# A fused two-layer language-model tower: loads and order of the fill changed, routing of the experts in two parts

## The edit

Four things. (1) ScalarE's queue issues the three first-attention weights without waiting for the first gathered rows (`rows0`). (2) In the fill, operations are reordered on VectorE, GpSimd, TensorE and ScalarE, and one wait of `projections` is left out for t = 2. (3) The one-hot rows, ranks and places of the first BE = 14 tiles are computed inside causal steps B + 2 and B + 3 (one `idle(4)` goes); the last two tiles follow after the last logits. For this the tables move to other parts of `v_all`. (4) The rest of the routing is rewritten: a prefix sum over experts in three additions, both token terms in one product of 46 columns, and fewer `idle` matmuls.

```diff
-        act.wait_ge(s["rows0"], 16)
         act.dma_start(wqT, rows(dr["L0_attn_wqT"], KD)).then_inc(s["w0_in"], 16)
...
# GpSimd, step_0
+            second_roots(1)
             rstd("a1", 0, 2, 1e-5)
-            second_roots(1)
# TensorE, projections
-                pe.wait_ge(s["a_done"], min(t + 2, B))
+                if t > 2:
+                    pe.wait_ge(s["a_done"], min(t + 2, B))
# TensorE, step_0
+            normed_T(1)
             rows_T(2)
-            normed_T(1)
# ScalarE, step_0
             attention_rows_out(1)
-            expert_scale(1)
             attention_exp(1, b6)
             attention_values(1)
+            expert_scale(1)
             maxima_values_out(0)
+            normed_T_out(1)
             rows_T_out(2)
-            normed_T_out(1)
# VectorE, step_0
             attention_max(1, b6)
+            values_ri(1)
             row_maxima(0)
-            values_ri(1)
+            attended(1, b6)
+            second_stats(1)
             embedding_normed(2, None)
...
-            attended(1, b6)
-            second_stats(1)
+            second_normed(1)
             embedded(3)
             attention_normed(2)
-            second_normed(1)
# VectorE, step_ab (block_output(u) is the addition that makes x3, before at the end of the step)
             if i == 1:
                 embedded(4)
+                values_ri(3)
+                block_output(0)
...
# TensorE, causal steps
+        def first_ranks():
+            pe.wait_ge(s["r_dve"], R_FIRST_HOT)
+            pe.matmul(b0[:, 0:BE * E], before[:], r_hot_b[:, 0:BE, :].rearrange("p b e -> p (b e)"), start=True,
+                      stop=False, skip_group_check=True)
+            for d in range(1, BE):
+                pe.matmul(b0[:, d * E:BE * E], ones_b[:], r_hot_b[:, 0:BE - d, :].rearrange("p b e -> p (b e)"),
+                          start=False, stop=d == BE - 1, skip_group_check=True)
+            for x in range(BE):
+                ins = pe.matmul(b3[:, 0:3 * E], ones_b[:], r_hot_b[:, x, :].unsqueeze(1).to_broadcast([P, 3, E]),
+                                start=x == 0, stop=False, skip_group_check=True)
+            ins.then_inc(s["r_pe"], 1)
...
             if u is not None:
                 evicted_T(u, i)
+            if i == B + 2:
+                first_ranks()
...
-            if i == B + 2:
-                idle(4, b7)
...
# TensorE, routing: before idle(8), 1 + 15 + 16 products, idle(32), 32 products of 23 columns
+        idle(7, b7)
         pe.wait_ge(s["e_lgs"], B)
+        pe.wait_ge(s["r_dve"], R_LAST_HOT)
+        pe.matmul(b3[:, 0:2 * E], before[:], r_hot_b[:, BE:B, :].rearrange("p b e -> p (b e)"), start=False, stop=False,
                   skip_group_check=True)
...
+        idle(16, b7)
+        pe.wait_ge(s["r_hots"], 2)
+        for x in range(B):
+            ins = pe.matmul(b2[:, 0:2 * NJ], r_hot_c[:, x, :], r_token[:, x, :], start=x == 0, stop=x == B - 1)
         ins.then_inc(s["r_pe"], 1)
# VectorE, step_d
+            if i == B + 2:
+                dve.wait_ge(s["h_PV"], B - 1)
+                dve.wait_ge(s["w1_in"], 16 * 8)
+                for x in r_sum:
+                    chain(dve.memset(x, 0.0))
+                hot_of(0, BE)
+            if i == B + 3:
+                dve.wait_ge(s["h_PV"], B)
+                places_of(0, BE // 2)
...
+            if i == B + 3:
+                places_of(BE // 2, BE)
...
+            if i == B + 2:
+                dve.wait_ge(s["r_pe"], 1)
+                ranks_of(0, BE, b0[:, 0:BE * E])
# VectorE, routing
         dve.wait_ge(s["e_lgs"], B)
+        hot_of(BE, B)
+        dve.wait_ge(s["r_pe"], 2)
+        chain(dve.tensor_tensor(r_cmp, b3[:, 2 * E:3 * E].unsqueeze(2).to_broadcast([P, E, B]),
                                 c_("tiles").unsqueeze(1).to_broadcast([P, E, B]), ALU.is_gt))
+        chain(dve.tensor_reduce(r_sum[0][:, 4:4 + E], r_cmp, AX.X, ALU.add))
+        for k, (x, y) in enumerate(((0, 1), (1, 2), (2, 1))):
+            chain(dve.tensor_tensor(r_sum[y][:, 4:4 + E], r_sum[x][:, 4:4 + E], r_sum[x][:, 4 - 2 ** k:4 + E - 2 ** k],
+                                    ALU.add))
+        ranks_of(BE, B, b3[:, 0:2 * E])
+        places_of(BE, B)
+        chain(dve.tensor_tensor(r_tmp, r_hot, r_base.unsqueeze(1).to_broadcast([P, B, E]), ALU.mult))
+        chain(dve.tensor_reduce(r_slot, r_tmp, AX.X, ALU.add))
+        chain(dve.tensor_tensor(r_a, r_slot, r_over, ALU.add))
...
         chain(dve.tensor_copy(r_id, b2[:, 0:NJ]))
+        chain(dve.tensor_tensor(r_id, b2[:, NJ:2 * NJ], r_id, ALU.add))
```

More of the change, by code:

```diff
@@ L231, in program @@
     es_sum = es[:, 4:6, :]
-    free = [0]
+    free = [H * P]
+    BE = B - 2
     def table(shape, dt=F32):
@@ L247, in program @@
     r_max = table((1, B))[:, 0, :]
-    r_n = table((1, E))[:, 0, :]
-    r_ci = table((1, E))[:, 0, :]
-    r_base = table((1, E))[:, 0, :]
     r_slot = table((1, B))[:, 0, :]
@@ L254, in program @@
     r_b_i = table((1, B), I32)[:, 0, :]
+    r_over = table((1, B))[:, 0, :]
     r_a = table((1, B))[:, 0, :]
     r_b = table((1, B))[:, 0, :]
+    r_sum = [table((1, 4 + E))[:, 0, :] for _ in range(3)]
+    r_ci = r_sum[1][:, 4:4 + E]
+    r_base = r_sum[1][:, 3:3 + E]
     r_cmp = table((E, B))
@@ L263, in program @@
     r_hot_a = table((B, NJ))
-    r_token = [table((B, NJ), BF16) for _ in range(2)]
-    r_hot_c = table((B, P), BF16)
+    r_token = table((B, 2 * NJ), BF16)
+    r_hot_c = v_all[:, 0:B * P // 2].bitcast(BF16).rearrange("p (b t) -> p b t", b=B)
     sg = v_all[:, 0:I]
@@ L284, in program @@
     out = dr["out"]
+    R_FIRST_HOT = 3 + 6
+    R_LAST_HOT = R_FIRST_HOT + 7 + 2 + 6
     block = ctx.enter_context(nc.Block())
@@ L1123, in _ @@
             step_d(i)
-        idle(8, b7)
+        idle(7, b7)
         pe.wait_ge(s["e_lgs"], B)
-        pe.wait_ge(s["r_dve"], 6)
-        hot = r_hot_b
-        pe.matmul(b0[:, 0:B * E], before[:], hot.rearrange("p b e -> p (b e)"), start=True, stop=False,
+        pe.wait_ge(s["r_dve"], R_LAST_HOT)
+        pe.matmul(b3[:, 0:2 * E], before[:], r_hot_b[:, BE:B, :].rearrange("p b e -> p (b e)"), start=False, stop=False,
                   skip_group_check=True)
[L1132 to L1144, removed]
+        pe.matmul(b3[:, E:3 * E], ones_b[:], r_hot_b[:, BE, :].unsqueeze(1).to_broadcast([P, 2, E]), start=False,
+                  stop=False, skip_group_check=True)
+        pe.matmul(b3[:, 2 * E:3 * E], ones_b[:], r_hot_b[:, BE + 1, :], start=False, stop=True,
+                  skip_group_check=True).then_inc(s["r_pe"], 1)
+        idle(16, b7)
+        pe.wait_ge(s["r_hots"], 2)
+        for x in range(B):
+            ins = pe.matmul(b2[:, 0:2 * NJ], r_hot_c[:, x, :], r_token[:, x, :], start=x == 0, stop=x == B - 1)
         ins.then_inc(s["r_pe"], 1)
@@ L1679, in attended, with block_output @@
             dve.tensor_tensor(h[:, z, :], bank[:, 0:D], h[:, z, :], ALU.add).then_inc(s["a_done"], 1)
+        def block_output(u):
+            dve.wait_ge(s["b_Wo"], u + 1)
+            dve.wait_ge(s["b_xb"], u + 1)
+            if due(u - 1):
+                dve.wait_ge(s["n2_ag"], u - 1)
+                dve.wait_ge(s["c_T"], u - 1)
+            dve.tensor_tensor(x3[u % 2], b5[:, D:2 * D], xb[u % 3], ALU.add).then_inc(s["b_x3"], 1)
         def step_0():
@@ L1766, in step_ab @@
                 value_weights()
-            if z is not None and i > 0:
+            if z is not None and i > 1:
                 values_ri(z)
@@ L1779, in step_ab @@
                 rotations(2, b4)
[L1780 to L1786, removed]
+            if u is not None and i != 1:
+                block_output(u)
             if z is not None and i > 0:
@@ L1872, in step_d3, with chain, c_, hot_of @@
             keys_out(2, b7)
+        done = [0]
+        def chain(ins):
+            done[0] += 1
+            ins.then_inc(s["r_dve"], 1)
+            dve.wait_ge(s["r_dve"], done[0])
+        def c_(name):
+            lo, n = CST[name]
+            return cst[:, lo:lo + n]
+        def hot_of(lo, hi):
+            n = hi - lo
+            top = r_max[:, lo:hi]
+            tmp = r_tmp[:, lo:hi, :]
+            chain(dve.tensor_reduce(top, LG[:, lo:hi, :], AX.X, ALU.max))
+            chain(dve.tensor_tensor(tmp, LG[:, lo:hi, :], top.unsqueeze(2).to_broadcast([P, n, E]), ALU.is_ge))
+            chain(dve.tensor_tensor(tmp, tmp, c_("rank").unsqueeze(1).to_broadcast([P, n, E]), ALU.mult))
+            chain(dve.tensor_reduce(top, tmp, AX.X, ALU.max))
+            chain(dve.tensor_tensor(r_hot[:, lo:hi, :], tmp, top.unsqueeze(2).to_broadcast([P, n, E]), ALU.is_equal))
+            chain(dve.tensor_copy(r_hot_b[:, lo:hi, :], r_hot[:, lo:hi, :]))
+        def ranks_of(lo, hi, ps):
+            tmp = r_tmp[:, lo:hi, :]
+            chain(dve.tensor_tensor(tmp, ps.rearrange("p (b e) -> p b e", e=E), r_hot[:, lo:hi, :], ALU.mult))
+            chain(dve.tensor_reduce(r_slot[:, lo:hi], tmp, AX.X, ALU.add))
```

(33 more changed lines are left out.)

## The program it belongs to

```python
h = word_emb[ids] + pos_emb + type_emb[types]; h = layernorm(h) * gamma + beta
h = h + L0_attn(layernorm(h))    # scores from x@wq, x@wk over one tile; values from softmax(wv)
h = h + L0_ffn(layernorm(h))     # 16-head latent attention, then 8 experts, all weighted by a gate
h = h + L1_attn(layernorm(h))    # 16-head causal attention with rotary positions
# L1_ffn on x = layernorm(h): one expert for each token
logits = x @ router_w.T
expert = argmax(logits, axis=-1)                 # 8 experts
y = (silu(x @ gate_w[e].T) * (x @ up_w[e].T)) @ down_w[e].T     # e: the token's expert
h = h + y
```

## Where the time went without the edit

| | |
|---|---|
| runs (us) | 756.26, 755.78, 761.6 (median 756.26) |
| profiled execution, its own time | 755.73 us |
| its span in the profile | 754.0 us |
| granted TensorE clock, mean | 0.982 |
| busy: TensorE / VectorE / GpSimd / ScalarE | 92% / 55% / 46% / 36% |
| share of the chain that ended last: PE / DVE / ACT / POOL / issue / DMA | 82 / 5 / 3 / 3 / 3 / 2% |

### Its profile

One profiled execution on the slowest core, in us unless ns is written; L12 is line 12 of the kernel. 1 busy time (PEld: TensorE's weight loads), 2 busy tenths in 40 slices (PEclk: granted clock), 3 DMA queues, 4 the chain that ended last, 5 costly groups with the idle time before them and its releaser, 6 DMA issues.

```text
span 754.0 us, 16567 instructions
## 1 busy us (share of the span) xinstructions
PE 696.3 (92%) x5983; PEld 477.1 (63%) x5984; DVE 417.3 (55%) x912; ACT 271.9 (36%) x571; POOL 348.4 (46%) x590
## 2 busy tenths in 40 slices
PE   3877999999999999988999999989889999999992
PEld 1555666666666666555766677765457777777771
DVE  2565777777777776565676686663612222222220
ACT  1432444444444444334545555652011111111110
POOL 4635566677555554334544444432024444444431
PEclk9988999999999999999999999999999999999997
DMA  7600000000000000000440377500111111111110
GB/s 192 191 9 9 8 10 8 10 9 14 4 3 1 2 3 1 3 1 1 130 145 16 110 222 220 204 30 30 52 36 45 43 50 43 43 51 42 36 40 7
DMA packets 28053, 39.09 MB, mean 52 GB/s; under 512 B 5645, under 2 KB 21134, under 8 KB 27984
## 3 DMA queue, kind: packets, MB, share of 16 engines
q1 hardware_dynamic: 23088, 27.14, 11.6%
q0 software_dynamic: 4080, 10.23, 4.7%
q10 hardware_dynamic: 816, 0.79, 0.4%
HBM read 31.72 MB, written 7.21 MB: 52 GB/s over the span
## 4 chain that ended last, share of the span: by engine, by line
PE 82%; DVE 5%; ACT 3%; POOL 3%; issue 3%; DMA 2%; SPq 0%; ACTq 0%; POOLq 0%; DVEq 0%
PE PS L678 32%; PE PS L1153 15%; PE PS L1168 8%; PE PS L953 5%; PE PS L672 4%; PE PS L774 2%; PE PS L825 2%; POOL v_all L580 2%; PE PS L959 2%; PE PS L1000 2%; PE PS L863 2%; PE PS L1184 2%; PE PS L730 1%; PE PS L768 1%; PE PS L689 1%
## 5 line engine op out<-in xcount | busy, mean ns | idle before, releaser
L678 PE MATMUL PS<-W 128*128 128x512 f32 (+3 forms) x840 | 232.7, 422 | 12.6 <-DMA W<-in_L_attn_wvT 10.3
L678 PEld LDWEIGHTS PS<-W 128*128 128x128 f32 x840 | 134.0, 197 | 77.0 <-issue 44.8
L1153 PE MATMUL PS<-W,late 128*128 x368 | 116.5, 460 | 1.8 <-DVE late L2014 1.8
L1206 ACT ACTIVATE W<-PS 128x256 f32<-128x256 f32 (+1 forms) x178 | 64.7, 382 | 105.3 <-PE PS L672 48.3
L1153 PEld LDWEIGHTS PS<-W,late 128*128 128x128 f32 x368 | 68.0, 190 | 32.9 <-issue 2.3
L434 POOL TENSOR_SCALAR rs<-mv 128x1 f32<-128x1 f32 x80 | 18.5, 232 | 112.5 <-DVE mv L1509 111.0
L631 POOL DMA_INDIRECT out<-v_all,si x23 | 23.2, 1011 | 80.2 <-DVE v_all L1991 80.2
L452 POOL TENSOR_TENSOR rs<-rs,neghalf 128x1 f32<-128x1 f32 x96 | 54.7, 570 | 8.0
L2006 DVE TENSOR_TENSOR v_all<-PS,v_all 128x704 f32<-128x704 f32 x23 | 20.5, 892 | 57.6 <-PE PS L1153 57.6
L1206 ACT ACTIVATE late<-PS 128x512 f32<-128x512 f32 (+1 forms) x27 | 16.1, 597 | 98.1 <-PE PS L1184 76.6
L573 POOL TENSOR_TENSOR pad<-late 128x256 f32<-128x256 f32 x32 | 22.6, 728 | 54.7 <-DVE late L1844 54.7
(11 more groups left out here) (175 smaller groups left out, 1217.6 us busy)
## 6 DMA issues: line engine op xcount, KB each, us to landing
W<-in_gateT SPq DMA_DIRECT2D x8, 704.0 KB, 4.6
W<-in_upT SPq DMA_DIRECT2D x8, 704.0 KB, 5.9
W<-in_downT SPq DMA_DIRECT2D x8, 448.0 KB, 7.5
W<-in_L_ffn_We SPq DMA_DIRECT2D x8, 256.0 KB, 5.8
h_rows<-h SPq DMA_DIRECT2D x16, 128.0 KB, 1.9
W<-in_downT SPq DMA_DIRECT2D x8, 256.0 KB, 6.4
W<-W SPq DMA_DIRECT2D x64, 2.0 KB
xn_rows<-causal SPq DMA_DIRECT2D x8, 128.0 KB, 1.7
```

The lines of the kernel that those rows point to most:

```text
L678: ins = pe.matmul(dst, a, b, start=n == 0, stop=n == len(lhsT) - 1)
L1153: ins = pe.matmul(PS[:, 1 + 2 * half + n, 0:IH], xsT[u][:, k, :], w, start=k == 0, stop=k == KD - 1)
L1206: act.activation(dst, src, ACT.Copy, **k).then_inc(s[sem], 1)
```

## A guess before measuring

TensorE (92% busy) was taken to bound most of the kernel, with savings where it waits, in the fill and the routing: 756.26 - 6 - 4 + 0.3, about 746.5 us, range 742 to 751.

## On the chip

New time over old: 0.987, so faster.

The changed kernel took 748.14 us (median of 4 runs, 747.28 to 750.38), against 758.34 us for the kernel before (4 runs, those of the first table among them). The ratio is 0.987, 95% interval 0.9839 to 0.9901: faster by 1.3%. The profiled execution took 748.05 us with a span of 746.3 us (754.0 before) and a mean granted clock of 0.978 (0.982 before). The profiled execution of the kernel before was among its fastest: 755.73 us, where 19 later runs of it have a median of 757.57 us. So the two traces are 7.7 us apart, of some 10 us between the medians; where the rest lies, no trace shows.

A forecast was written before the change was run, and what follows sets the result against it.

The forecast's parts named there:

- the fill: Fill of the first four tiles, where TensorE waits: early weights, reordered first step and step 1 give about 6 us.
- early weights: In the fill, attention weights travel beside the gather instead of waiting for the first gathered rows: 3 us remain.
- step 0: Reordered first step: reciprocal out from behind a 2.29 us row-maximum reduction, 2 us weight scaling out of ScalarE's way: 1.5 us.
- step 1: In the fill, the reciprocal at 67.48 us moves up by about 3 us, of which 1.5 to 2 counted.
- The routing: VectorE chain from last logits (530.21 us) to tables (544.06 us): 4 us less, with 0.3 us charged for moved tiles.
- The delay of the gather: In the fill, early weights delay the gather: about 1 us taken off their gain.
- The places: In the routing chain, the places of 2.29 us shrink to about 0.4 us.
- the additions: In the routing chain, seven additions of 1.32 us become three of 0.2.
- The narrower one-hot rows: In the routing chain, the hot rows get narrower; no size given.
- the new small operations: In the routing chain, three or four small operations of 0.2 to 0.3 us come in against the gain.
- The last causal steps: The moved 14 tiles fall into gaps there, where TensorE runs fillers; 0.3 us charged.

## Afterwards

### Why the prediction held in sum and missed in its terms

The forecast was 746.5 us, in a range of 742 to 751, faster by over 1% with a chance of 0.73. Measured were 748.14 us, a ratio of 0.987. The direction and the size held, but by errors that cancelled, which is luck. In the two traces the fill gave 5.2 us of the 6 that were forecast, but not where they were looked for: the early weights and the new step 0, counted at 4.5 us together, left the products of step 1 0.8 us later than before, and step 1, counted at 1.5 to 2 us, gave 6.1. The routing gave 4.4 us less 0.8 and less 1.2, that is 2.4 us instead of 3.7.

**The main cause of the gain is the new order of VectorE in step 1.** With that order alone put back, the kernel took 757.3 us, as slow as before (ratio 0.9989, 0.9965 to 1.0012). In the traces a landmark in step 2 (the products of exponentials and values) came at 77.87 us before, at 72.63 after, and at 79.21 with the order put back. In the kernel before, the reciprocal of the fourth tile stood on VectorE behind a normalization that waits for GpSimd, and TensorE paused 4.15 us for it; with the reciprocal moved ahead, the pause was 1.24 us. The order also moves one addition; the two were not run apart. Putting the order back cost some 9 us, more than the 6.6 us between these landmarks; its trace has another 3.3 us in one causal step at a lower clock, and whether they belong to the order is open. The order alone in the kernel before was not measured.

**The step that failed: step 1, counted at 1.5 to 2 us.** It was worth about 6.1 us between the two traces: the products ahead of the pause lay 0.83 us later after the change than before, the landmark 5.24 us earlier. The prediction let the reciprocal move up by about 3 us and counted only part of that. It did move by 2.9 us against the products ahead of the pause (67.48 us before, 65.42 after, with these 0.83 us later), and the whole of it came off the pause. And the sum left out that TensorE's clock was lower behind the long pause: mean granted clock 0.77 from 63 to 78 us before, 1.00 after, and eight products at 2.90 us instead of 1.48. With 18 filler matmuls put into the pause of the kernel before, the wait as it was, the landmark came 2.6 us earlier and the time fell by 2.7 us (754.76 against 757.43 us, ratio 0.9958, 0.9934 to 0.9982). So of the 6.1 us the shorter pause is 2.9, the clock 2.6, and about 0.5 fit a wait of TensorE's that the change also leaves out: with it the eight products started 1.26 us behind the product that ended the pause, without it 0.76 us.

**Early weights, counted at 3 us.** The delay of the gather came as forecast (landed at 8.65 instead of 7.34 us), and the first tile's transposes started 4.6 us earlier (15.82 instead of 20.44 us). But at the row maxima of step 0 only 0.43 us was left (38.02 against 38.45). TensorE now had pauses of 2.23 and 1.88 us among its first products, the mean granted clock from 15 to 22 us was 0.59, and 12 products took 3.4 instead of 2.0 us; later 16 products took 3.17 instead of 2.47. In both kernels the first eight products ran slowly (634 ns each; four of their shape near 63 us in the kernel before took 379 ns each); the changed kernel then ran slowly a second time. With the wait of these loads put back alone, the median was 748.77 us (ratio to the kernel before 0.9883, 0.9846 to 0.9921; 0.987 for the whole change), but its profiled execution, the slowest of four, was 3 us later in step 2, partly as its weights landed late. The term is between 0 and 3 us; the runs don't settle it.

**Step 0, counted at 1.5 us.** It gave nothing that shows: with the old order of step 0 in the changed kernel the time was 748.53 us, and the landmark moved by 0.06 us. The second tile's output came 2.65 us earlier (38.76 instead of 41.41 us), but GpSimd then did the second tile's roots ahead of the third's, and the third tile's transposes came at 45.68 instead of 44.87 us.

**The routing, counted at 4 less 0.3 us.** The chain is 4.4 us shorter (13.85 to 9.45 us), near the 4 that were forecast, but the terms don't add up to it. The places (2.29 us, then 0.43) and the additions (1.32, then 0.57) gave 2.6 us, as counted. The narrower one-hot rows, which had no price, gave 0.65 us (1.85 to 1.20 us), and the new small operations were to take back 0.6 to 1.2 us. What the sum left out is VectorE's wait for TensorE's counts, which fell by 0.9 us, from

```profile
533.61 0.29 DVE L1944 TENSOR_TENSOR v_all<-PS,cst 128x128 f32<-128x128 f32 x1 [1.36 <-PE PS L1136]
```

in the kernel before to

```profile
527.66 0.29 DVE L1993 TENSOR_TENSOR v_all<-PS,cst 128x128 f32<-128x128 f32 x1 [0.47 <-PE PS L1150]
```

in the changed one. These come to about 4.1 us, so the new small operations cost nothing on balance: others fell away.

The last causal steps cost 0.8 us, not 0.3: the places were put on VectorE while GpSimd works out the last tile's root, and GpSimd's first operation there took 0.89 us instead of 0.22, most of the 0.8 us. In the kernel before:

```profile
527.27 0.22 POOL L434 TENSOR_SCALAR rs<-mv 128x1 f32<-128x1 f32 x1 [6.89 <-DVE mv L1509]
```

In the changed kernel:

```profile
521.81 1.06 DVE L1925 TENSOR_TENSOR v_all<-v_all,cst 128x896 bf16<-128x896 f32 x1
522.05 0.89 POOL L438 TENSOR_SCALAR rs<-mv 128x1 f32<-128x1 f32 x1 [6.88 <-DVE mv L1520]
...
523.69 0.41 DVE L1528 TENSOR_SCALAR late<-h,mv,rs 128x256 f32<-128x256 f32 x1 [0.82 <-DVE v_all L1925]
```

GpSimd's operation ends 0.07 us after VectorE's. The Trainium skill, page "SBUF — State Buffer", section "SBUF: two separate sides", has VectorE and GpSimd share a port pair under an exclusive lock, which a VectorE operation with two SBUF inputs holds for its whole length against a GpSimd operation that reads SBUF. The trace agrees with that rule.

The new routing alone, in the fill of before, made no difference that could be measured (758.69 us, ratio 1.0006, 0.9985 to 1.0027). Its trace shows where the 4.4 us went, and more: 0.8 us to the last causal steps, 3.3 us to one causal step at a lower clock (0.66 from 355 to 365 us), 2.05 us to a later start of the first expert tile behind 16 fillers that took 6.19 us (3.63 before). In the changed kernel itself that start came 1.2 us later than before, behind fillers of 5.31 us. A theory that a pause of 2.12 us ahead of the inverting product lowers this last clock fell: with more fillers there the pause was 0.40 us and the fillers behind the tables still took 5.31 us. What lowers the clock in these two places, and whether the routing has a part in it, stays open.

### What to carry to other kernels

A pause of TensorE can have two prices, as in step 1 here: the wait itself (2.9 us) and the slower products behind it (2.6 us). Read the granted clock of the stretch after it, and time the same products in a later step at full clock, before saying what a shorter wait is worth. In a fill, look for the operation that stands in program order behind a wait it doesn't need, and follow the gain to a landmark a step or two on, since a tile that comes earlier may only wait longer at the next engine. Work moved into the gaps of one engine can still hold up another that is on the path, here by 0.7 us.

### What the runs showed of the hardware

In step 1, after a pause of 4.15 us TensorE's products ran at the lower clock level for about 6 us (mean granted clock 0.50 from 68 to 74 us), and after 1.24 us they didn't. Yet the length of one pause doesn't tell it all. In one causal step TensorE paused 1.47 us in four traces: behind it 12 products took 3.29 us in the kernel before and in the changed one, 5.72 us with step 1's order put back and 5.64 us with the new routing alone.

VectorE was slower beside GpSimd, too. While GpSimd copied the pads, a VectorE operation that takes 0.48 us elsewhere took 1.41 us and ended 0.29 us after the copy, in the changed kernel:

```profile
22.32 1.58 POOL L523 COPY W<-W 128x1536 f32<-128x1536 f32 x1 [4.26 <-DMA W<-in_pads]
...
22.78 1.41 DVE L1662 SCALAR_TENSOR_TENSOR h<-W,rs 128x256 f32<-128x256 f32 x1
```
